# Late chunks of four tables by 64 samples instead of eight tables by 32, each four tables a tile of their own

### Which function is being tuned?

```python
# dense (2048, 13), sparse_idx (2048, 26), emb (26, 12500, 64)
x = relu(dense @ Wb0 + bb0); x = relu(x @ Wb1 + bb1); d = relu(x @ Wb2 + bb2)   # 13 -> 512 -> 256 -> 64
sp = emb[arange(26)[None, :], sparse_idx]
T = concatenate([sp, d[:, None, :]], axis=1)            # (2048, 27, 64)
Z = einsum('bnd,bmd->bnm', T, T)
li, lj = tril_indices(27, -1)
h = concatenate([d, Z[:, li, lj]], axis=1)              # 64 + 351
h = relu(h @ Wt0 + bt0); h = relu(h @ Wt1 + bt1)        # 415 -> 512 -> 256
return sigmoid(h @ Wt2 + bt2).reshape(-1)               # 256 -> 1
```

### What was edited?

The four late chunks hold four tables of 64 samples each. Chunks 0 and 1 make up tables 16 to 19, chunks 2 and 3 tables 20 to 23. `ps_gram[:, k]` takes the late products of tile `k`, and `stand_late`, `turn_late_feat`, `move_late` and `top_0_late` are run once for each tile, the first as soon as chunks 0 and 1 are multiplied. ScalarE moves both tiles. The table bases of the late index columns are written in place by eight fills. TensorE's order in the last step is new, `stay_busy` among it. The number of gathers and the rows of each stay.

```diff
 def turned_late(l, h):
-    b, gh = divmod(l, 2)
-    part, ts = slice(DIM * h, DIM * (h + 1)), slice(EARLY, VECS)
-    source = ps_turn[(LAST_NR + l) % 2][part, 0, :].rearrange("p (t v g) -> p t v g", t=LATE_N, v=4)
+    k, b = divmod(l, 2)
+    part, ts = slice(DIM * h, DIM * (h + 1)), slice(EARLY + LATE_T * k, EARLY + LATE_T * (k + 1))
+    source = ps_turn[(LAST_NR + l) % 2][part, 0, :].rearrange("p (t v g) -> p t v g", t=LATE_T, v=4)
...
 def gram_chunk(l):
-    b, gh = divmod(l, 2)
-    for g in range(4 * gh, 4 * gh + 4):
-        summed = gram_of(1, b, g, slice(0, SLOTS), slice(EARLY, VECS))
+    k, b = divmod(l, 2)
+    mv = slice(EARLY + LATE_T * k, EARLY + LATE_T * (k + 1))
+    for g in range(HALF // 2):
+        at = 2 * LATE_T * (b * (HALF // 2) + g)
+        for v in range(4):
+            c = 64 + 16 * v + b * (HALF // 2) + g
+            summed = nc.tensor.matmul(ps_gram[32 * v:32 * v + SLOTS, k, at:at + 2 * LATE_T],
+                                      vecs_st[:, c, :], vecs_mv[:, c, :, mv], start=True, stop=True)
     summed.then_inc(late_summed, 1)
...
-def turn_late_feat():
-    pe.wait_ge(late_stood, 1)
-    for k in range(LATE_TILES):
-        turned = nc.tensor.transpose(late_blocks[k], late_s[:, k, :], ident[:, :])
-    turned.then_inc(late_turned, 1)
+def turn_late_feat(k):
+    pe.wait_ge(late_stood, k + 1)
+    nc.tensor.transpose(late_blocks[k], late_s[:, k, :], ident[:, :]).then_inc(late_turned, 1)
...
-def top_0_late(m):
-    if m == 0:
-        pe.wait_ge(late_low, 1)
-    for k in range(LATE_TILES):
-        if m == 0 and k == 1:
-            pe.wait_ge(late_high, 1)
+def top_0_late(k, blocks=range(T0 // P)):
+    pe.wait_ge(late_moved, k + 1)
+    last = k == LATE_TILES - 1
+    for m in blocks:
         summed = nc.tensor.matmul(top_0_blocks_last(m // 2)[:, m % 2, :],
                                   wt0_late_sb[:, k, m * P:(m + 1) * P],
-                                  late_t[:, k, :], start=False, stop=(m % 2 == 1 and k == LATE_TILES - 1))
-    if m % 2 == 1:
-        summed.then_inc(t0_summed, 1)
+                                  late_t[:, k, :], start=False, stop=(last and m % 2 == 1))
+        if last and m % 2 == 1:
+            summed.then_inc(t0_summed, 1)
...
 # TensorE, last step
     turn_last(10)
+    gram_early()
     top_1_bias(i, 1)
     turn_late(0)
-    gram_early()
-    stay_busy(1)
+    stay_busy(2)
     turn_late(1)
-    stay_busy(1)
+    turn_feat_last()
     gram_chunk(0)
-    turn_feat_last()
+    turn_late(2)
     gram_chunk(1)
-    turn_late(2)
     top_0_early(0)
     top_0_early(1)
     gram_chunk(2)
+    turn_late_feat(0)
+    turn_late(3)
     top_0_early(2)
-    turn_late(3)
     top_0_early(3)
     gram_chunk(3)
-    stay_busy(1)
-    turn_late_feat()
-    stay_busy(1, ps_gram[:, 1, 0:T1])
-    for m in range(T0 // P):
-        top_0_late(m)
+    top_0_late(0)
+    turn_late_feat(1)
+    top_0_late(1)
     top_1_sum(i, 1)
...
 # ScalarE, last step
     spread_late(2)
+    move_late(0)
     spread_late(3)
-    move_late()
+    move_late(1)
...
-def stand_late():
-    dve.wait_ge(late_summed, CHUNKED)
-    products = ps_gram[:, :, 0:HALF * LATE_N].rearrange("p b (c v) -> p v b c", v=LATE_N)
-    nc.vector.transpose(late_s[:, :, :].rearrange("p k c -> p (k c)"), products).then_inc(late_stood, 1)
-
-def move_late():
-    dve.wait_ge(late_turned, 1)
-    nc.vector.tensor_copy(late_t[:, 1, :], late_blocks[1]).then_inc(late_high, 1)
+def stand_late(k):
+    dve.wait_ge(late_summed, 2 * k + 2)
+    products = ps_gram[:, k, 0:2 * HALF * LATE_T].rearrange("p (c v) -> p v c", v=LATE_T)
+    nc.vector.transpose(late_s[:, k, :], products).then_inc(late_stood, 1)
...
 # VectorE, last step
     spread_last(10)
+    turn_early()
     spread_late(0)
-    turn_early()
     spread_late(1)
     spread_late(2)
+    stand_late(0)
     spread_late(3)
-    stand_late()
-    move_late()
+    stand_late(1)
```

More of the change, by code:

```diff
@@ L90 @@
 CHUNKED = 4
-CHUNK_C = 64 // CHUNKED
+LATE_T = 4
 COPIED_L, COPIED_H = 2, 0
@@ L189, in build @@
         idx_row = sb("idx_row", [P, IDX_COLS], I32)
-        late_tables = sb("late_tables", [P, 32], I32)
-        late_tables_t = sb("late_tables_t", [P, 32], I32)
         fetch_raw = sb("fetch_raw", [2 * PARTS, (STEPS + 1) * PART], I32)
@@ L239, in build @@
         last_base_ready = sem("last_base_ready")
-        late_tables_ready = sem("late_tables_ready")
-        late_tables_turned = sem("late_tables_turned")
         rows_turned = sem("rows_turned")
@@ L263, in build @@
         late_turned = sem("late_turned")
-        late_low = sem("late_low")
-        late_high = sem("late_high")
+        late_moved = sem("late_moved")
         feat_packed = sem("feat_packed")
@@ L328, in turned_late @@
         def turned_late(l, h):
-            b, gh = divmod(l, 2)
-            part, ts = slice(DIM * h, DIM * (h + 1)), slice(EARLY, VECS)
-            source = ps_turn[(LAST_NR + l) % 2][part, 0, :].rearrange("p (t v g) -> p t v g", t=LATE_N, v=4)
+            k, b = divmod(l, 2)
+            part, ts = slice(DIM * h, DIM * (h + 1)), slice(EARLY + LATE_T * k, EARLY + LATE_T * (k + 1))
+            source = ps_turn[(LAST_NR + l) % 2][part, 0, :].rearrange("p (t v g) -> p t v g", t=LATE_T, v=4)
             for vecs in (vecs_st[part, 64:, ts], vecs_mv[part, 64:, h, ts]):
-                yield vecs.rearrange("p (v b e g) t -> p b e t v g", v=4, b=2, e=2)[:, b, gh], source
+                yield vecs.rearrange("p (v b g) t -> p b t v g", v=4, b=2)[:, b], source
         def load_places(engine, h, q, i):
@@ L413, in _ @@
                                     fill=0.0, base=0, channel_multiplier=1).then_inc(ident_ready, 1)
-            nc.gpsimd.iota(late_fetch_base[:, :], [[VOCAB, 2], [0, CHUNK_C]], base=LATE * VOCAB,
-                           channel_multiplier=2 * VOCAB).then_inc(late_fetch_base_ready, 1)
+            nc.gpsimd.iota(late_fetch_base[:, :], [[0, PART]], base=(LATE + LATE_T * (COPIED_L // 2)) * VOCAB,
+                           channel_multiplier=VOCAB).then_inc(late_fetch_base_ready, 1)
             nc.gpsimd.iota(idx_base[:, LAST_COLS:LAST_TABLE_COLS], [[2 * VOCAB, 2 * PAIRED_RUNS], [0, 4]],
@@ L791, in spread_late, with move_late @@
                 moved.then_inc(vecs_act, 1)
-            def move_late():
-                act.wait_ge(late_turned, 1)
-                nc.scalar.activation(late_t[:, 0, :], late_blocks[0], ACT.Copy).then_inc(late_low, 1)
+            def move_late(k):
+                act.wait_ge(late_turned, k + 1)
+                nc.scalar.activation(late_t[:, k, :], late_blocks[k], ACT.Copy).then_inc(late_moved, 1)
             def pack(i, u):
@@ L1068, in _ @@
             nc.vector.memset(ones[:, :], 1.0).then_inc(filled, 1)
[L1070 to L1073, removed]
+            for k in range(LATE_TILES):
+                for t in range(LATE_T):
+                    nc.vector.memset(idx_base[32 * t:32 * (t + 1), LATE_COLS + 4 * k:LATE_COLS + 4 * (k + 1)],
+                                     (LATE + LATE_T * k + t) * VOCAB).then_inc(last_base_ready, 1)
             nc.vector.memset(idx_base[:, LAST_TABLE_COLS:LATE_COLS], (FETCHED - 1) * VOCAB).then_inc(last_base_ready, 1)
[L1075 to L1078, removed]
             dve.wait_ge(pair_base_ready, 1)
@@ L1091, in _ @@
                 if n == 1:
-                    dve.wait_ge(last_base_ready, 3)
+                    dve.wait_ge(last_base_ready, 10)
                 if n == 0:
@@ L1151 @@
     pair_idx = last[:, 0:FETCHED - 1].reshape(2, 64, 2 * PAIRED_RUNS, 2, 2).transpose(3, 1, 2, 0, 4).reshape(P, -1)
-    late_idx = last[64:, LATE:LATE + LATE_N].reshape(4, 2, 2, 4, LATE_N, 2).transpose(4, 0, 3, 1, 2, 5).reshape(P, -1)
+    late_idx = last[64:, LATE:LATE + LATE_N].reshape(4, 2, 8, LATE_TILES, LATE_T, 2).transpose(4, 0, 2, 3, 1, 5).reshape(P, -1)
     fetch_idx = idx[:, :, FETCHED, :].reshape(PARTS, PART, STEPS, 2).transpose(3, 0, 2, 1).reshape(2 * PARTS, STEPS * PART)
```

### Where does the old version spend its time?

How to read it: one execution, slowest core, us unless ns; L and a number is a source line. 1 busy time by engine, 2 the same in 40 slices (tenths; PEclk the granted TensorE clock), 3 DMA queues, 4 the chain that set the end, 5 groups by cost and what they waited for, 6 DMA issues and landing times.

```text
span 516.8 us, 12019 instructions
## 1 busy us (share of the span) xinstructions
PE 307.2 (59%) x3245; PEld 225.3 (44%) x3245; DVE 253.0 (49%) x409; ACT 19.3 (4%) x44; POOL 378.8 (73%) x407
## 2 busy tenths in 40 slices
PE   4699983654362644734447435564546483569787
PEld 1233333652262523723237333453426461367666
DVE  6444866782373435633256433572454534465332
ACT  1000000000000000000000000000000000014322
POOL 5777777777777777777777777777777777777770
PEclk9996897895577765767557675675756765679799
DMA  6655324434344432444424444344333444221110
GB/s 209 117 28 29 29 30 27 30 28 28 32 28 28 28 29 28 29 27 28 28 29 28 29 27 29 27 29 28 28 30 27 29 27 29 28 29 27 29 30 4
DMA packets 20729, 17.87 MB, mean 35 GB/s; under 512 B 11955, under 2 KB 13244, under 8 KB 20665
## 3 DMA queue, kind: packets, MB, share of 16 engines
q0 software_dynamic: 12768, 13.10, 31.3%
q1 hardware_dynamic: 5178, 3.76, 4.5%
q10 hardware_dynamic: 2732, 0.51, 2.9%
HBM read 17.33 MB, written 0.01 MB: 34 GB/s over the span
## 4 chain that ended last, share of the span: by engine, by line
POOL 72%; issue 23%; PE 2%; DMA 1%; POOLq 0%; DVE 0%; ACT 0%; ACTq 0%; DVEq 0%
POOL rows L431 72%; DMA rows<-in_emb,idx_row 1%; DMA idx_raw<-in_idx 1%; PE ps_t L683 0%; PE ps_gram L569 0%; POOLq L158 0%; PE ps_t L627 0%; PE ps_feat L596 0%; PE ps_t L617 0%; POOLq L428 0%; PE ps_feat L627 0%; PE ps_turn L534 0%; PE ps_feat L617 0%; PE ps_gram L596 0%; DVE ht_w L990 0%
## 5 line engine op out<-in xcount | busy, mean ns | idle before, releaser
L431 POOL DMA_INDIRECT rows<-in_emb,idx_row x399 | 377.0, 945 | 124.5 <-issue 121.4
L502 PE MATMUL ps_turn<-ident,rows 128*128 128x128 f32 x182 | 40.4, 362 | 142.1 <-DMA rows<-in_emb,idx_row 133.5
L927 DVE COPY vecs_st<-ps_turn 128x512 f32<-128x512 f32 (+1 forms) x49 | 46.9, 958 | 110.2 <-PE ps_turn L502 109.8
L927 DVE COPY vecs_mv<-ps_turn 64x512 f32<-64x512 f32 (+1 forms) x98 | 96.2, 981 | 0.7
L502 PEld LDWEIGHTS ps_turn<-ident,rows 128*128 128x128 f32 x182 | 26.9, 182 | 156.8 <-issue 151.9
L549 PE MATMUL ps_gram<-vecs_mv,vecs_st 128*32 128x54 f32 x1792 | 40.4, 274 | 29.9 <-DVE vecs_mv L927 15.6
L549 PEld LDWEIGHTS ps_gram<-vecs_mv,vecs_st 128*32 128x32 f32 x1792 | 37.4, 156 | 34.4 <-DVE vecs_mv L927 18.4
L683 PE MATMUL ps_t<-wt_sb,ht_t 128*128 128x256 f32 x128 | 51.4, 571 | 0.0
L683 PEld LDWEIGHTS ps_t<-wt_sb,ht_t 128*128 128x128 f32 x128 | 35.0, 287 | 15.2 <-issue 8.5
L963 DVE STREAM_TRANSPOSE gram_s<-ps_gram 128x864 f32<-128x864 f32 x15 | 16.2, 1083 | 42.6 <-PE ps_gram L549 39.5
L662 PE MATMUL ps_t<-feat_t,wt_sb 117*128 117x128 f32 x180 | 36.1, 357 | 0.5 <-ACT feat_t L805 0.5
(11 more groups left out here) (97 smaller groups left out, 260.2 us busy)
## 6 DMA issues: line engine op xcount, KB each, us to landing
fetched<-in_emb ACTq DMA_DIRECT2D x1024, 0.2 KB
fetched<-in_emb SPq DMA_DIRECT2D x1024, 0.2 KB
rows<-in_emb,idx_row POOLq DMA_INDIRECT x399, 3.5
rows<-in_emb SPq DMA_DIRECT2D x128, 0.2 KB
wt_sb<-in_wt SPq DMA_DIRECT2D x1, 1024.0 KB
wb_sb<-in_wb SPq DMA_DIRECT2D x1, 512.0 KB
wt_early_sb<-in_wt_early SPq DMA_DIRECT2D x1, 512.0 KB
wt_late_sb<-in_wt_late SPq DMA_DIRECT2D x1, 512.0 KB
```

The source lines that it names most:

```text
L431: nc.gpsimd.indirect_dma_start(to, None, emb_rows, bass.IndirectOffsetOnAxis(idx_row[:, c:c + 1], 0)).then_inc(landed, 16)
L502: turned = nc.tensor.transpose(ps_turn[r % 2][:, j, :], rows[:, first + j, :], ident[:, :])
L927: moved = nc.vector.tensor_copy(to, source)
```

### How fast was the old version?

| | before |
|---|---|
| median of 3 runs | 517.73 us (517.39 to 519.84) |
| profiled execution | 519.21 us, span 516.8 us |
| TensorE busy | 307.2 us (59%) |
| VectorE busy | 253.0 us (49%) |
| ScalarE busy | 19.3 us (4%) |
| GpSimd busy | 378.8 us (73%) |
| mean granted TensorE clock | 0.729 of full speed |

### What was predicted before the run?

GpSimd's row gathers and issue gaps were taken to set the time, 95% of the chain, leaving only the tail to move. Its terms summed to about 1.1 us less: 516.6 us, 0.2% faster, range 515.7 to 517.6.

### Faster or slower?

About level: a run takes 0.38% more time than it did.

| | before | after |
|---|---|---|
| median of 35 runs each | 518.39 us (517.33 to 522.36) | 520.25 us (518.41 to 524.58) |
| ratio, 95% interval | | 1.0038 (1.0023 to 1.0054) |
| runs over 520 us | 2 of 35 | 18 of 35 |
| median of the runs up to 520 us | 518.37 us | 519.10 us |
| profiled execution, its span | 519.21 us, 516.8 us | 518.80 us, 517.1 us |

The kernel became slower, by 0.38%, where 0.2% faster was forecast. The two kernels differ in their spread, not only in the middle: half of the runs after lie over 520 us, where of the runs before hardly any do. The profiled execution of after is one of the lower half.

What follows compares the result with a forecast made beforehand.

Steps and rivals of the forecast that it cites:

- the sum: Stretch behind the last gather: all gains and losses there added up, about 1.1 us less.
- 0.2 to 0.4 us less for an earlier turn of the fourth chunk: Tail on TensorE: one turn less and chunk 3 turned earlier, its predecessors holding less work, 0.2 to 0.4 us less.
- The second top layer: End of the tail: its 1.74 us were to stay as before.
- GpSimd's cadence: First to last gather: 399 gathers of 128 rows stay, so this 95% of the chain of waits stays.
- The products behind the last move: Late pairs times weights: four products instead of eight, about half of 1.98 us, so 1.0 us less.
- The landing of the last rows: Last gather, started at 503.14, lands near 507.1 after 3.98 us, some 10 us before the span's end.
- The strongest way to the other side: Reordered TensorE queue: turn 3 behind the first tile's turn and two VectorE operations, chunk 3 held back 1.5 us, 518.1 us.

Runs made afterwards that it cites:

- Two variants of the new kernel: The kernel after with two spare matmuls ahead of the early products (ratio 1.0026), or 32 tiny matmuls ahead of the last step's first products (1.0024).

### Why was the prediction wrong?

**The main cause.** The change doubles the matmuls of the late products. A matmul there makes the products of one pair of samples, and a chunk of 64 samples has 32 pairs where one of 32 had 16; each pair is now visited twice, once for each four tables. So a chunk issues 32 matmuls of 8 columns (64 matmul records) instead of 16 of 16, and takes 0.65 us instead of 0.38, as fewer columns save nothing at that size. That is 4 x 0.27 = 1.1 us in a tail in which TensorE is the chain from the second late turn on. The 256 more instructions (64 more matmuls, of two weight loads and two matmul records each) are also what makes TensorE run out of fetched ones: it stands for 0.80 us in the third chunk, at a place that is a whole number of 256 records from every other stop seen, and goes on 1.34 us behind the end of a 16 KB packet of instructions. With the new order kept and half of these matmuls left out, the kernel took 517.26 us (ratio 0.9971, 0.9954 to 0.9988) without a stop; with each of the remaining ones issued twice, 519.17 us (1.0014, 0.9997 to 1.0030) with one of 1.03 us. These two leave out the same half of the late products and differ in the number of matmuls alone, which thus makes 1.9 us; and the old layout and order with their matmuls issued twice lost 0.32% as well (1.0019 to 1.0045).

**The step that failed** is the sum, in its term "0.2 to 0.4 us less for an earlier turn of the fourth chunk". It was given on the ground that TensorE has less to do ahead of that turn, and the chunks' own matmuls, which doubled, were never counted. The turn came 0.4 us later. With the two terms left out, the matmuls' time and the stop, the sum comes to -1.1 + 1.1 + 0.8 = +0.8 us; the runs up to 520 us have a median of 519.10 us against 518.37, +0.7.

A smaller term failed as well. The second top layer was to stay at 1.74 us and took 2.01, in the halved kernel too. Before, all eight products behind the last move gave ScalarE time to move the first half of the hidden units by 511.84; with four, that move ended at 512.27, and the layer's first product waited for it.

**What was right.** GpSimd's cadence did not move (last gather at 502.97 us against 503.14). The products behind the last move fell from 1.98 to 1.16 us. A gain of about the forecast 1.1 us is there once the matmuls are no more than before: the kernel with half of them took 517.26 us for 518.59, 1.3 us less.

**The landing of the last rows** was put at 507.1, by the 3.98 us that the chain gave an earlier gather. In the halved kernel the turn of these rows follows 3.0 us behind the start of their gather, so they are there sooner. The tail was TensorE's and not the gather's, and what was added to TensorE's stream counted nearly in full: 1.9 us, in the halved kernel with its matmuls issued twice, for 1.2 us of matmuls and a stop of 1.03. After the change the last turn came at 507.7, later than the 507.3 of before.

**The size beyond that** lies in the runs over 520 us, 18 of 35, of before 2. In the one of them that was profiled TensorE's clock halves: at 522.38 us the stop lasted 1.06 us, and right behind it the granted clock was half from 508.4 to 515.3, at the same work as in the execution of 518.80 us, whose clock stayed full after a stop of 0.80 us. Two variants of the new kernel, profiled at 522.49 and 525.30 us, show the same: stops of 1.10 and 1.98 us and half clock from 508.5 and 508.0. Two kernels kept the clock in their profiled executions, the old layout with its matmuls issued twice (520.34 us) and the halved one with its own issued twice (519.54 us), behind stops of 0.79 and 1.03 us. In the halved kernel, without a stop, no run of twelve passed 519.06 us; the kernel before has none either, and 2 of its 35 runs took over 520 us. That the stop is what lets the clock fall fits most of these, but 1.03 without a fall and 1.06 with one is no clean line, and the idle time was not made longer or shorter by itself: the link is borne out by order in time and by the kernel without the stop, whose fewer, wider matmuls could also have their part. The clock also falls where there is no such stop, as at 485.0 us in the trace of 518.80 us. Nor is it shown that all 18 runs are of this kind: 11 of them lie between 520.25 and 521.68 us, and no run of the kernel after in that stretch was profiled. The share of runs over 520 us varied, 18 of 35 in one set and 4 of 12 in another of the same kernel, and the ratio with it (1.0038, and 1.0019 with 0.9995 to 1.0043).

**The strongest way to the other side** was named as TensorE's queue holding the fourth chunk's turn back by 1.5 us behind the first tile's turn and VectorE, at 518.1 us for a before of 517.73. The place was near and the reason wrong: TensorE did not have to wait for VectorE, which had transposed the first tile by 505.33; it lacked instructions, in the chunk ahead of that turn.

**How short is too short** the traces show as well. In eight of the nine stops TensorE went on 3.5 to 3.9 us after it had passed the boundary before (in the kernel after, record 6363 at 503.66 and the stop's end at 507.22), and in none of the ten traces did any 256 records from boundary to boundary go by faster than in about 3.5 us. Without its stop the kernel after would have needed 2.76 us for these 256 records; the kernel before took 4.87 us or more for every 256 of the last step and has no stop.

**What stays open** is when a piece is fetched. Ahead of eight of the nine stops the fetch begins 0.85 to 1.5 us after TensorE passes the boundary before. But with 32 matmuls put in 38 us before the end, which moves the boundaries by 128 instructions, it began at 505.07, 3.7 us after the boundary passed at 501.35, and the stop, now in the second chunk, lasted 1.98 us. The same move made by 33 matmuls close to the tail left 0.06 us of a stop, in a kernel whose tail ran later as a whole.

### What carries over to other kernels?

Before a tile is cut another way, count the instructions of each piece: for matmuls as small as these (8 or 16 columns) time goes by their number, not their columns. A long run of them in straight code can also outrun the instruction fetch, here when 256 instructions were to go by in under 3.5 us; a gap put down to "issue" within a group of like matmuls, always before the same record, is its mark. Where the spread of the runs changes with the median, take profiles of high and of low runs before explaining the median.

### What did the runs show of the hardware?

- Fetched instructions came in packets of 16,384 bytes, and a stop ended 1.21 to 1.55 us behind the end of such a packet, in nine stops of seven traces. The stops stood before records 5851, 6363, 6619 and 6875 of TensorE, all multiples of 256 apart, whatever stood there. They ended 3.5 to 3.9 us after the record 256 places earlier had started, in one case of nine 6.5 us.
- Fp32 matmuls with 128x32 weights took 20 ns each in turn on four column groups, with 8 columns and with 16 alike (32 of them in 0.65 and 0.67 us). With 8 columns and the same weights each time, 33 of them all into one place of one column group took 2.26 us, 68 ns each, and 32 spread over the four groups 0.72 us.
- At half clock four matmuls with 86x128 weights and 128 columns took 1.71 us for 0.89, 1.9 times as long, but a chunk of 32 small ones 0.97 for 0.65, 1.5 times.
